# Gated cross-attention and MLP block: the value product moved ahead of the queries, the first half's queries and maxima by 128 tokens, the left-over scores in two row groups of 64, epsilon added on POOL

## The chip, the cores and the metric

One Trainium2 chip, all 8 cores, each with its own 512 tokens; nothing is exchanged between cores. The metric is device microseconds of the slowest core. The kernel before takes 57.82 us (median of three runs, 57.80 to 57.89).

## The reference

x is 4 x 1024 x 256, the context 77 keys of 256 channels for each batch, 16 heads of 16 channels, MLP width 1024.

```python
x = x + tanh(g_xattn[0]) * attention(layernorm(x), ctx, Wq, Wk, Wv, Wo)   # softmax(q k^T) v, no mask
x = x + tanh(g_ffn[0]) * mlp(layernorm(x), ternary(W1), b1, ternary(W2), b2)
# ternary(w) = clip(round(w / mean(abs(w))), -1, 1); mlp has an exact gelu between its products
```

## The kernel before

A core's 512 tokens are two halves (c = 0, 1) of 256 tokens, each of two subtiles (j = 0, 1) of 128 (`SUB`); 256 channels are two tiles h of 128 (8 heads each). The five engines have hand-written queues, in the order of the calls at the end of each engine's block; every dependency is a semaphore. Products that need accuracy split an f32 value into an f16 high part and an f16 low part (q_hi, q_lo; K_hi, K_lo; p_hi, p_lo; h_hi, h_lo).

Stages of a half: statistics and normalising on DVE (`statistics`, `variance`, `normalize`, L508 to L525) with the power -1/2 on POOL (`inverse_deviation`, L259); transposes on TensorE and a copy on ACT; queries (`query`, L753); score maxima: `max_scores` (L773, pairs of row groups of 64, 64 keys) and `leftover_max_scores` (L793, the 13 keys left over), reduced on DVE (`maxima` L549, `leftover_maxima` L556, `all_maxima` L562), transposed (`max_transposes` L809) and copied by ACT (`maxima_T` L391); then scores again, transposed: `pair_scores` (L817, four row groups of 32, 64 keys of two heads at a time) and `left_scores` (L841, one product of 128 x 104: 8 heads times 13 keys, most of it zeros from `kmask`), each with a `_shift` product that subtracts the maxima; exponentials on ACT (L395); `attend` (L868) against the values with a column of ones; division on DVE (`head_outputs` L581); output projection (`project` L907), residual (L591), second layer norm, MLP (`mlp_in`, `mlp_out`).

What sets the order around the change: TensorE's list L965 to L1079 is strict. Between the stages it holds `fill` and `keep_busy` calls (L715 to L726), products of ones into an idle bank. The value product (`values`, L763) stands behind the first half's maxima products, as its two accumulators lie in bank 6, which the query product of h = 0 also uses, so it waits for `q_lo_set[0]`. `context_rows` (L265) on POOL spreads the context for it; `values_copy` (L377) on ACT takes it out. The weights' mean magnitude is eight ACT passes (`weight_size` L382), summed by `weight_sum` (L861) and `weight_scale` (L602). SP's list of loads is x[0], Wk, x[1], Wq, Wv, W1, small, Wo, W2 (L211 to L219).

## Time and profile before

| what | us |
|---|---|
| median of three runs | 57.82 |
| the profiled execution, its own time | 57.68 |
| its span, slowest core (core 5) | 55.7 |
| spans of the other cores | 54.9 to 55.4 |
| TensorE busy | 50.5 (91%) |
| VectorE (DVE) busy | 40.6 (73%) |
| ScalarE (ACT) busy | 33.1 (59%) |
| GpSimd (POOL) busy | 17.1 (31%) |

TensorE's busy time holds the products of ones, which compute nothing that is used, so 91% is not its share of needed work. A merged row of a timeline or of the chain covers a run of equal instructions; its length ends with the last of them. Granted clock is 1.000 on every core.

### The profile page before, as it was taken

The page shows a single profiled execution, that of the slowest core. Times are in us where ns is not written, and L with a number is a line of the kernel's source. Part 1 is how long each engine was busy: PE and PEld are TensorE (multiplying, and loading weights), DVE is VectorE, ACT ScalarE, POOL GpSimd, SP SyncE. Part 2 cuts the span into 40 slices and gives each one's busy share as a digit, 9 for nine tenths or more (in the row PEclk, how much of TensorE's full clock was granted, in tenths as well). Part 3 has the DMA queues.
Part 4 walks back from the last instruction along what each step waited for, and adds up shares of the span by engine and source line. Part 5 has one row for each costly group of instructions (what it writes and reads, how often), then busy time and mean ns, then how long its engine had stood idle before and what let it go on. Part 6 is the DMA issues. An engine that isn't in the chain of part 4 may idle for free.

```text
span 55.7 us, 1322 instructions; the slowest of 8 cores (54.9 to 55.7 us)
## 1 busy us (share of the span) xinstructions
PE 50.5 (91%) x469; PEld 41.4 (74%) x469; DVE 40.6 (73%) x96; ACT 33.1 (59%) x75; POOL 17.1 (31%) x43
## 2 busy tenths in 40 slices
PE   1999999999999969799999997999999999999900
PEld 1999797848866637588996894788877889888600
DVE  3307498626997399999399599999999986385930
ACT  1804015239937789575989300699999999953000
POOL 3756508970087002500080004000610000496000
DMA  0499798989920000000000000000000000000072
GB/s 0 91 280 135 265 374 300 279 256 340 353 118 0 12 0 0 0 0 12 0 0 6 0 6 0 0 0 12 0 0 0 0 0 0 12 0 0 16 266 95
DMA packets 2022, 4.49 MB, mean 81 GB/s; under 512 B 224, under 2 KB 992, under 8 KB 1760
## 3 DMA queue, kind: packets, MB, share of 16 engines
q1 hardware_dynamic: 1872, 4.33, 25.3%
q10 hardware_dynamic: 144, 0.08, 0.8%
q8 instruction: 4, 0.07, 0.5%
q14 instruction: 2, 0.02, 0.1%
HBM read 3.89 MB, written 0.52 MB: 79 GB/s over the span
## 4 chain that ended last, share of the span: by engine, by line
PE 84%; DVE 8%; issue 2%; ACT 1%; DVEq 0%
PE psum L960 13%; PE psum L941 13%; PE psum L719 9%; PE psum L916 7%; PE psum L759 7%; PE psum L726 6%; PE psum L891 5%; PE psum L733 4%; PE psum L769 3%; PE psum L826 3%; PE psum L851 3%; PE psum L903 2%; PE psum L787 2%; PE psum L813 2%; PE psum L749 2%
## 5 line engine op out<-in xcount | busy, mean ns | idle before, releaser
L629 DVE TENSOR_TENSOR h_lo<-h_f,h_hi 128x512 f16<-128x512 f32 x8 | 6.1, 793 | 2.3 <-ACT h_hi L353 2.3
L432 ACT ACTIVATE h_f<-psum,small_s 128x256 f32<-128x256 f32 x16 | 7.1, 476 | 0.7 <-PE psum L941 0.6
L960 PE MATMUL psum<-W_t,h_hi 128*128 128x256 f16 x32 | 7.3, 272 | 0.1
L960 PE MATMUL psum<-W_t,h_lo 128*128 128x256 f16 x32 | 7.3, 272 | 0.0
L262 POOL TENSOR_TENSOR rstd<-var_eps,neg_half 128x2 f32<-128x2 f32 x4 | 3.2, 805 | 12.1 <-DVE var_eps L517 12.1
L401 ACT ACTIVATE probs<-psum 128x512 f32<-128x512 f32 (+1 forms) x10 | 5.6, 601 | 1.6 <-PE psum L857 1.0
L719 PE MATMUL psum<-ones 128*128 128x128 f32 x22 | 5.1, 428 | 1.2 <-DVE ones L640 1.2
L941 PE MATMUL psum<-x2T_lo,W_t 128*128 128x256 f16 x32 | 6.1, 273 | 0.0
L941 PE MATMUL psum<-x2T_hi,W_t 128*128 128x256 f16 x32 | 6.1, 273 | 0.0
L719 PEld LDWEIGHTS psum<-ones 128*128 128x128 f32 x22 | 4.8, 331 | 1.2 <-DVE ones L640 1.2
L726 PE MATMUL psum<-ones_h 128*128 128x256 f16 x31 | 5.1, 292 | 0.5 <-ACT probs L401 0.5
L553 DVE TENSOR_REDUCE nm_pair<-psum 128x16 f32<-128x1024 f32 x4 | 4.7, 1217 | 1.2 <-PE psum L787 1.2
L311 POOL TENSOR_TENSOR y<-x,b_g 128x512 f32<-128x512 f32 x2 | 2.9, 1495 | 7.4 <-ACT b_g L422 7.4
L388 ACT ACTIVATE w_mag<-W_s 128x512 f32<-128x512 f32 x8 | 5.0, 631 | 0.1
L304 POOL TENSOR_TENSOR p_lo<-probs,p_hi 128x512 f16<-128x512 f32 x2 | 2.3, 1161 | 9.0 <-ACT p_hi L353 9.0
L353 ACT ACTIVATE h_hi<-h_f 128x512 f16<-128x512 f32 x8 | 4.7, 633 | 0.0
L726 PEld LDWEIGHTS psum<-ones_h 128*128 128x128 f16 x31 | 3.3, 111 | 1.2 <-issue 0.7
L916 PE MATMUL psum<-Wo_s,oT 128*128 128x256 f32 x16 | 3.9, 386 | 0.0
L759 PE MATMUL psum<-xT,Wq_s 128*128 128x256 f32 x16 | 3.9, 386 | 0.0
L353 ACT ACTIVATE oT<-psum 128x256 f32<-128x256 f32 x4 | 1.4, 384 | 4.1 <-PE psum L903 4.1
L960 PEld LDWEIGHTS psum<-W_t,h_hi 128*128 128x128 f16 x32 | 3.1, 98 | 1.0 <-issue 0.6
L941 PEld LDWEIGHTS psum<-x2T_hi,W_t 128*128 128x128 f16 x32 | 3.1, 98 | 0.5
(125 smaller groups left out, 117.8 us busy)
## 6 DMA issues: line engine op xcount, KB each, us to landing
W_s<-W SPq DMA_DIRECT2D x2, 1024.0 KB, 10.7
x_s<-x SPq DMA_DIRECT2D x2, 256.0 KB, 4.6
out<-y SPq DMA_DIRECT2D x4, 128.0 KB, 1.8
Wk_s<-Wk SPq DMA_DIRECT2D x1, 256.0 KB, 4.9
Wq_s<-Wq SPq DMA_DIRECT2D x1, 256.0 KB, 6.1
Wv_s<-Wv SPq DMA_DIRECT2D x1, 256.0 KB, 6.0
Wo_s<-Wo SPq DMA_DIRECT2D x1, 256.0 KB, 10.2
small_s<-small SPq DMA_DIRECT2D x1, 133.0 KB, 9.7
```

The costliest lines, as they stand in the source:

```text
L353: nc.scalar.activation(dst, src, ACT.Copy).then_inc(done, 1)
L388: nc.scalar.activation(w_mag[:, :], flat(w_s)[:, i * W_PART:(i + 1) * W_PART], ACT.Abs, accum_out=wabs[:, w, i:i + 1]).then_inc(wabs_set, 1)
L401: nc.scalar.activation(probs[c][:r, g, :], s_bank[c][g][:r, :], ACT.Exp).then_inc(exp_done[c], 1)
L432: nc.scalar.activation(h_f[c][:, f, :], f_bank[n % 3][:, 0:TOK], ACT.Gelu, bias=b1[:, f:f + 1]).then_inc(gelu_done, 1)
L553: nc.vector.tensor_reduce(nm_pair[c][:, j, :], psum[:, b:b + 2, :].rearrange("p s (h m) -> p (s h) m", m=KP), AX_X, ALU.max, negate=True). ...
L629: nc.vector.tensor_tensor(h_lo[c][:, 2 * i:2 * i + 2, :], h_f[c][:, 2 * i:2 * i + 2, :], h_hi[c][:, 2 * i:2 * i + 2, :], ALU.subtract).the ...
L719: nc.tensor.matmul(idle_bank[:, 0:P], ones[:, :], ones[:, :], start=True, stop=True)
L726: nc.tensor.matmul(bank[b][:, 0:TOK], ones_h[:, 0:P], ones_h[:, :], start=True, stop=True)
L759: ins = nc.tensor.matmul(q_bank[c][h], Wq_s[:, k, h * P:(h + 1) * P], xT[c][:, k, :], start=(k == 0), stop=(k == KT - 1))
L916: ins = nc.tensor.matmul(wo_bank[c][j][:, 0:D], oT[c][:, k, j * P:(j + 1) * P], Wo_s[:, k, :], start=(k == 0), stop=(k == KT - 1))
L941: ins = nc.tensor.matmul(f_bank[n % 3][:, 0:TOK], W1_t[:, k, f * P:(f + 1) * P], part[c][:, k, :], start=(k == 0 and part is x2T_hi), stop ...
L960: ins = nc.tensor.matmul(y_bank[c][j][:, 0:D], part[c][:, f, cols], W2_t[:, f, :], start=(f == 0 and part is h_hi), stop=(f == FT - 1 and ...
```

## The change

It does six things.

1. Loads: Wv and Wq ahead of x[1]. The context rows are spread by ACT (three copies) instead of POOL (two); the value product is two calls in banks 0 and 1, woven with the first half's transposes, ahead of the queries.
2. The first half's transposes, token copies, queries, q_hi and q_lo go by 128 tokens (j) rather than by channel tile (h); all max products of j = 0 come first. `K_hi` on DVE stands behind the second half's statistics.
3. The left-over scores: KL_hi and KL_lo hold 4 heads x 13 keys and 12 zero columns, and each product becomes two of 64 rows x 64 columns. The maxima keep the old layout in a new tile KL_max, one more POOL operation. `hs_left` takes three ACT copies; `V_left` and the left-over exponentials have 128 rows.
4. Layer norms: per subtile, POOL adds epsilon and takes the power, so eight additions and eight powers on POOL stand where DVE had four additions and POOL four powers.
5. All p_hi copies on ACT (six; before, two there and four on DVE).
6. Fifteen fill products stand where there were 31, and the lists of ACT, DVE and TensorE are reordered, down to the MLP's (where the same products come in another order, with the fill of two ahead of them taken out).

```diff
-        xT_bank = bank[5]
+        xT_bank = [bank[5], bank[2]]
         q_bank = [[bank[6][:, 0:TOK], bank[7][:, 0:TOK]], [bank[7][:, 0:TOK], bank[7][:, TOK:2 * TOK]]]
-        v_bank = [bank[6][:, 0:D], bank[6][:, D:2 * D]]
+        v_bank = [bank[0][:, 0:D], bank[1][:, 0:D]]
         mx_first = [[0, 2], [6, 4]]
         ml_bank = [bank[4], bank[0]]
...
+            sp.dma_start(Wv_s[:, :, :], Wv).then_inc(in_wv, 16)
+            sp.dma_start(Wq_s[:, :, :], Wq).then_inc(in_wq, 16)
             sp.dma_start(x_s[1][:, :, :], x[1]).then_inc(in_x[1], 16)
-            sp.dma_start(Wq_s[:, :, :], Wq).then_inc(in_wq, 16)
-            sp.dma_start(Wv_s[:, :, :], Wv).then_inc(in_wv, 16)
             sp.dma_start(W1_s[:, :, :], W1).then_inc(in_w1, 16)
             sp.dma_start(small_s[:, :], small).then_inc(in_small, 16)
...
+                pool.wait_ge(mv_set[w][c], j + 1)
+                nc.gpsimd.tensor_tensor(var_eps[w][c][:, j:j + 1], mean_var[w][c][:, j, 1:2], eps[:, :], ALU.add
+                                        ).then_inc(ve_set[w][c], 1)
+                pool.wait_ge(ve_set[w][c], j + 1)
+                nc.gpsimd.tensor_tensor(rstd[w][c][:, j:j + 1], var_eps[w][c][:, j:j + 1], neg_half[:, j:j + 1], ALU.pow
                                         ).then_inc(rstd_set[w][c], 1)
-
-            def context_rows():
-
-                pool.wait_ge(in_ctx, 16)
-                for rows, keys_of, n in ((ctx_pair, slice(0, KP), 2), (ctx_left, slice(KP, NK), HH)):
-                    m = keys_of.stop - keys_of.start
...
             values(1)
             values_high_low()
             probs_low(0, 1)
             probs_low(1, 0)
-            inverse_deviation(1, 0)
-            inverse_deviation(1, 1)
+            inverse_deviation(1, 0, 0)
+            inverse_deviation(1, 0, 1)
...
-                copy(q_hi[0][:, h, :], q_bank[0][h], q_hi_set[0])
+            def first_tokens_T(j):
+                act.wait_ge(xT_done[0], j + 1)
+                copy(xT[0][:, :, j * P:(j + 1) * P], xT_bank[j][:, 0:KT * P].rearrange("p (k n) -> p k n", k=KT), xT_set[0])
+
+            def second_tokens_T():
+                act.wait_ge(xT_done[1], SUB)
+                copy(flat(xT[1]), xT_bank[0], xT_set[1])
+
+            def first_queries_high(j):
+                act.wait_ge(q_done[0], j + 1)
+                copy(q_hi[0][:, :, j * P:(j + 1) * P], q_bank[0][j].rearrange("p (h n) -> p h n", h=KT), q_hi_set[0])
 
             def second_queries_high():
                 act.wait_ge(q_done[1], KT)
...
@@ -438,38 +465,44 @@
 
             act.dma_start(ctx_s[:, :, :], ctx).then_inc(in_ctx, 16)
 
+            context_rows()
+            first_tokens_T(0)
+            keys_T()
+            values_copy(0)
+            first_tokens_T(1)
+            values_copy(1)
             selectors_copy()
-            keys_T()
-            tokens_T(0)
             first_queries_high(0)
             first_queries_high(1)
-            tokens_T(1)
+            second_tokens_T()
             weight_size(0, W1_s, in_w1, 0)
             weight_size(0, W1_s, in_w1, 1)
             weight_size(0, W1_s, in_w1, 2)
-            values_copy(0)
-            values_copy(1)
             second_queries_high()
             maxima_T(0)
             weight_size(0, W1_s, in_w1, 3)
+            gate_tanh()
             exponentials(0, LEFT)
             exponentials(0, 1)
             exponentials(0, 2)
             exponentials(0, 0)
+            exponentials(0, 3)
             probs_high(0, 1)
-            gate_tanh()
-            exponentials(0, 3)
+            probs_high(0, 2)
+            probs_high(0, 0)
+            maxima_T(1)
             weight_size(1, W2_s, in_w2, 0)
-            maxima_T(1)
-            weight_size(1, W2_s, in_w2, 1)
             exponentials(1, LEFT)
             exponentials(1, 0)
             exponentials(1, 1)
             probs_high(1, 0)
+            probs_high(1, 1)
             exponentials(1, 2)
+            output_T(0, 0)
+            probs_high(1, 2)
+            output_T(0, 1)
             exponentials(1, 3)
-            output_T(0, 0)
-            output_T(0, 1)
+            weight_size(1, W2_s, in_w2, 1)
             weight_size(1, W2_s, in_w2, 2)
             weight_size(1, W2_s, in_w2, 3)
             output_T(1, 0)
...
-            def variance(w, c):
-                for j in range(SUB):
-                    dve.wait_ge(st_set[w][c], j + 1)
-                    nc.vector.bn_aggr(mean_var[w][c][:, j, :], stats[w][c][:, j, :]).then_inc(mv_set[w][c], 1)
-                dve.wait_ge(mv_set[w][c], SUB)
-                nc.vector.tensor_scalar(var_eps[w][c][:, :], mean_var[w][c][:, :, 1], EPS, None, ALU.add
-                                        ).then_inc(ve_set[w][c], 1)
-
-            def normalize(w, c, src, dst):
-
-                dve.wait_ge(rstd_set[w][c], 1)
-                for j in range(SUB):
-                    nc.vector.tensor_scalar(dst[:, j, :], src[:, j, :], mean_var[w][c][:, j, 0:1],
-                                            rstd[w][c][:, j:j + 1], ALU.subtract, ALU.mult).then_inc(xn_set[w][c], 1)
+            def variance(w, c, j):
+                dve.wait_ge(st_set[w][c], j + 1)
+                nc.vector.bn_aggr(mean_var[w][c][:, j, :], stats[w][c][:, j, :]).then_inc(mv_set[w][c], 1)
+
+            def normalize(w, c, j, src, dst):
+
+                dve.wait_ge(rstd_set[w][c], j + 1)
+                nc.vector.tensor_scalar(dst[:, j, :], src[:, j, :], mean_var[w][c][:, j, 0:1],
+                                        rstd[w][c][:, j:j + 1], ALU.subtract, ALU.mult).then_inc(xn_set[w][c], 1)
 
             def pair_keys_high():
...
@@ -643,59 +672,63 @@
                 nc.vector.memset(nm[c][:, :, :, :], 0.0).then_inc(nm_zero, 1)
 
             statistics(0, 0, 0, x_s[0], in_x[0], 16)
+            variance(0, 0, 0)
             statistics(0, 0, 1, x_s[0], in_x[0], 16)
-            variance(0, 0)
-            normalize(0, 0, x_s[0], xn[0])
+            variance(0, 0, 1)
+            normalize(0, 0, 0, x_s[0], xn[0])
+            normalize(0, 0, 1, x_s[0], xn[0])
             statistics(0, 1, 0, x_s[1], in_x[1], 16)
+            variance(0, 1, 0)
+            keys_low()
             statistics(0, 1, 1, x_s[1], in_x[1], 16)
-            variance(0, 1)
+            variance(0, 1, 1)
+            normalize(0, 1, 0, x_s[1], xn[1])
             pair_keys_high()
-            keys_low()
-            normalize(0, 1, x_s[1], xn[1])
+            normalize(0, 1, 1, x_s[1], xn[1])
             first_queries_low(0)
-            leftover_maxima(0)
             first_queries_low(1)
             maxima(0, 0)
             maxima(0, 1)
+            leftover_maxima(0)
             all_maxima(0)
             second_queries_low()
             maxima(1, 0)
             maxima(1, 1)
-            probs_high(0, 2)
             leftover_maxima(1)
             all_maxima(1)
+            weight_scale(0)
             probs_low(0, 2)
-            probs_high(0, 0)
-            weight_scale(0)
+            nearest(0, W1_s, 0)
             probs_low(0, 0)
-            nearest(0, W1_s, 0)
             nearest(0, W1_s, 1)
+            ternary(0, W1_t, 0)
             head_outputs(0, 0)
             head_outputs(0, 1)
-            probs_high(1, 1)
-            probs_high(1, 2)
             probs_low(1, 1)
             probs_low(1, 2)
             residual(0, 0)
+            statistics(1, 0, 0, x2[0], x2_set[0], 1)
             residual(0, 1)
-            statistics(1, 0, 0, x2[0], x2_set[0], 1)
+            variance(1, 0, 0)
             statistics(1, 0, 1, x2[0], x2_set[0], 2)
-            variance(1, 0)
+            variance(1, 0, 1)
...
+                                           xT[1][:, k, :], start=(k == 0), stop=(k == KT - 1))
+                ins.then_inc(q_done[1], 1)
+
+            def values(i):
                 pe.wait_ge(in_wv, 16)
-                pe.wait_ge(ctx_set, 2)
-                pe.wait_ge(q_lo_set[0], 1)
-                for i, (rows, r) in enumerate(((ctx_pair, P), (ctx_left, LROWS))):
-                    for k in range(KT):
-                        ins = nc.tensor.matmul(v_bank[i][:r, :], rows[:, k, :], Wv_s[:, k, :],
-                                               start=(k == 0), stop=(k == KT - 1))
-                    ins.then_inc(v_done, 1)
+                if i == 0:
+                    pe.wait_ge(ctx_set, 1)
+                else:
+                    pe.wait_ge(ctx_set, 3)
+                    pe.wait_ge(pool_chain, N_CONST["sel"])
+                for k in range(KT):
+                    rows = ctx_left[:, k, :, :].rearrange("p s n -> p (s n)") if i else ctx_pair[:, k, :]
+                    ins = nc.tensor.matmul(v_bank[i], rows, Wv_s[:, k, :], start=(k == 0), stop=(k == KT - 1))
+                ins.then_inc(v_done, 1)
 
...
                     if q is q_lo:
-                        pe.wait_ge(q_lo_set[c], (h + 1, 1)[c])
-                    nc.tensor.matmul(o, K[:, h, :, :].rearrange("p a m -> p (a m)"), q[c][:, h, :],
-                                     start=(h == 0 and K is KL_hi and q is q_hi), stop=False, skip_group_check=True)
+                        pe.wait_ge(q_lo_set[c], (SUB, 1)[c])
+                    for s in range(2):
+                        rows = slice(64 * s, 64 * s + 64)
+                        nc.tensor.matmul(s_bank[c][LEFT][rows, h * TOK:(h + 1) * TOK], K[rows, h, :], q[c][rows, h, :],
+                                         start=(h == 0 and K is KL_hi and q is q_hi), stop=False, skip_group_check=True)
 
             def left_scores_shift(c, h):
-                pe.wait_ge(hs_set, 2)
+                pe.wait_ge(hs_set, 4)
                 pe.wait_ge(nmT_set[c], 1)
-                nc.tensor.matmul(s_bank[c][LEFT][:LROWS, h * TOK:(h + 1) * TOK],
-                                 hs_left[:, h, :, :].rearrange("p a m -> p (a m)"), nmT[c][:, :],
+                nc.tensor.matmul(s_bank[c][LEFT][:, h * TOK:(h + 1) * TOK],
+                                 hs_left[:, h, :, :].rearrange("p s n -> p (s n)"), nmT[c][:, :],
                                  start=False, stop=True, skip_group_check=True).then_inc(sl_done[c], 1)
 
...
@@ -963,47 +1017,50 @@
                         ins.then_inc(f2_done[c], 1)
 
             keep_busy(11)
-            fill(6, 0, (ones_set, 2))
+            fill(2, 0, (ones_set, 2))
             keys()
-            fill(2, 0, (ones_set, 2))
-            token_transposes(0)
-            fill(6, 0, (ones_set, 2))
-            query(0, 0)
-            query(0, 1)
+            values(0)
+            token_transposes(0, 0)
+            values(1)
+            token_transposes(0, 1)
+            first_query(0)
+            first_query(1)
             max_scores(0, 0, 0)
+            max_scores(0, 1, 0)
+            token_transposes(1, 0)
+            token_transposes(1, 1)
+            leftover_max_scores(0)
             max_scores(0, 0, 1)
-            token_transposes(1)
-            max_scores(0, 1, 0)
             max_scores(0, 1, 1)
-            leftover_max_scores(0)
-            values()
-            query(1, 0)
-            query(1, 1)
+            fill(3, 6, (q_lo_set[0], 1))
+            second_query(0)
+            second_query(1)
             pair_scores(0, 0)
+            pair_scores(0, 1)
             max_transposes(0)
             left_scores(0, 0)
             left_scores(0, 1)
             left_scores_shift(0, 0)
             left_scores_shift(0, 1)
+            pair_scores_shift(0, 0)
+            pair_scores_shift(0, 1)
             max_scores(1, 0, 0)
             max_scores(1, 1, 0)
-            pair_scores(0, 1)
-            pair_scores_shift(0, 0)
-            pair_scores_shift(0, 1)
             max_scores(1, 0, 1)
             max_scores(1, 1, 1)
-            fill(7, 1, (exp_done[0], 2))
+            fill(3, 1, (exp_done[0], 2))
+            attend(0, LEFT)
             leftover_max_scores(1)
-            attend(0, LEFT)
             weight_sum(0)
-            max_transposes(1)
             pair_scores(1, 0)
             pair_scores(1, 1)
+            max_transposes(1)
+            attend(0, 1)
+            fill(2, 3, (wsum_set[0], 1))
             left_scores(1, 0)
             left_scores(1, 1)
             left_scores_shift(1, 0)
             left_scores_shift(1, 1)
-            attend(0, 1)
             pair_scores_shift(1, 0)
             pair_scores_shift(1, 1)
             attend(0, 2)
@@ -1012,15 +1069,15 @@
             attend(1, LEFT)
             output_transposes(0, 0)
             output_transposes(0, 1)
-            fill(2, 0, (exp_done[1], 1))
+            attend(1, 0)
             project(0, 0)
             project(0, 1)
-            attend(1, 0)
             attend(1, 1)
             attend(1, 2)
+            attend(1, 3)
+            fill(2, 0, (exp_done[1], 1))
             weight_sum(1)
-            attend(1, 3)
-            fill(4, 0, (exp_done[1], 1))
+            fill(1, 0, (exp_done[1], 1))
             output_transposes(1, 0)
             fill(2, 0, (exp_done[1], 1))
             output_transposes(1, 1)
@@ -1036,42 +1093,41 @@
             mlp_in(0, 6)
             mlp_in(0, 7)
             x2_transposes(1)
-            fill(2, 2, (x2T_lo_set[0], 1))
```

The rest of the MLP's list is a permutation of `mlp_in` and `mlp_out` calls. After it, 19 calls of `mlp_out` stand behind `mlp_in(1, 7)`, before it 15.

## Rows read from the trace of the kernel before

**Rows 1.** The page: the span, and TensorE's busy time

```profile
span 55.7 us, 1322 instructions; the slowest of 8 cores (54.9 to 55.7 us)
PE 50.5 (91%) x469; PEld 41.4 (74%) x469; DVE 40.6 (73%) x96; ACT 33.1 (59%) x75; POOL 17.1 (31%) x43
```

**Rows 2.** The chain that ended last: start us, length us, what

```profile
1.16 5.07 PE psum L719 x22
...
8.35 0.44 PE psum L733 x4
...
12.99 1.79 PE psum L769 x8
...
18.14 0.53 PE psum L857 x2
...
19.00 0.44 PE psum L826 x12
...
32.09 0.48 DVE x L594
```

**Rows 3.** Groups by line, whole span: busy us, mean ns | idle before

```profile
L726 PE MATMUL psum<-ones_h 128*128 128x256 f16 x31 | 5.1, 292 | 0.5 <-ACT probs L401 0.5
...
L353 ACT ACTIVATE p_hi<-probs 128x512 f16<-128x512 f32 x2 | 1.3, 638 | 0.0
```

**Rows 4.** Timeline of TensorE, several stretches: start us, us, instruction [idle before]

```profile
9.47 1.99 PE L759 MATMUL psum<-xT,Wq_s 128*128 128x256 f32 x8
11.40 0.39 PE L787 MATMUL psum<-K_hi,q_hi 64*128 64x256 f16 x4
...
20.50 0.92 PE L726 MATMUL psum<-ones_h 128*128 128x256 f16 x7 [0.50 <-ACT probs L401]
...
24.21 0.28 PE L826 MATMUL psum<-q_lo,K_hi 32*128 32x256 f16 x4
24.42 0.31 PE L851 MATMUL psum<-q_hi,KL_hi 128*104 128x256 f16 x1
```

**Rows 5.** Timeline of DVE, the maxima and the layer norms

```profile
8.58 0.69 DVE L531 TENSOR_TENSOR K_hi<-kT_hi,mask 128x512 f16<-128x512 f16 x1 [0.15 <-ACT kT_hi L353]
...
9.42 1.12 DVE L524 TENSOR_SCALAR xn<-x_s,mean_var,rstd 128x256 f32<-128x256 f32 x2
...
13.87 2.35 DVE L553 TENSOR_REDUCE nm_pair<-psum 128x16 f32<-128x1024 f32 x2
16.25 0.86 DVE L568 TENSOR_TENSOR nm<-nm_pair,nm_left 128x64 f32<-128x64 f32 x2
...
22.54 0.76 DVE L568 TENSOR_TENSOR nm<-nm_pair,nm_left 128x64 f32<-128x64 f32 x2
...
34.81 0.73 DVE L524 TENSOR_SCALAR x2n<-x,mean_var,rstd 128x256 f32<-128x256 f32 x2
```

**Rows 6.** Loads: x_s and Wv on core 5, Wv on core 2 (last figure: us to landing)

```profile
DMA to landing us min/median/max: 3.7/4.6/5.5
...
Wv_s<-Wv SPq DMA_DIRECT2D x1, 256.0 KB, 6.0
...
Wv_s<-Wv SPq DMA_DIRECT2D x1, 256.0 KB, 7.0
...
2.64 0.43 SPq L215 DMA_DIRECT2D Wv_s<-Wv  x1
```

**Rows 7.** Timeline of ACT

```profile
11.51 0.38 ACT L353 ACTIVATE q_hi<-psum 128x256 f16<-128x256 f32 x1 [0.48 <-PE psum L759]
...
25.55 0.60 ACT L401 ACTIVATE probs<-psum 104x512 f32<-104x512 f32 x1 [0.80 <-PE psum L857]
```

**Rows 8.** Timeline of POOL: a small addition, and the power at two places

```profile
2.25 0.20 POOL L321 TENSOR_TENSOR mask<-kmask 128x4 f32<-128x4 f32 x1
...
5.77 0.70 POOL L262 TENSOR_TENSOR rstd<-var_eps,neg_half 128x2 f32<-128x2 f32 x1 [0.39 <-DVE var_eps L517]
...
39.51 1.14 POOL L262 TENSOR_TENSOR rstd<-var_eps,neg_half 128x2 f32<-128x2 f32 x1 [5.09 <-DVE var_eps L517]
```

231 lines of the change are left out of this document (132 added, 99 removed).

## The prediction

> **What bounds the kernel now.** I read the page first: the slowest core spans 55.7 us and TensorE is busy for 91% of it [rows 1]. That looks like a full engine. The grouped lines correct it: 31 products of ones, 256 columns wide, take 5.1 us [rows 3], and the chain starts with 22 passes of ones [rows 2]. So part of the busy time is padding, and the question is where TensorE works because it must and where it is kept warm while another engine finishes.
>
> The chain of waits, read next, runs almost entirely over TensorE. Three places matter. The value product (1.79 us) stands on it, between the first half's maxima products and the second half's queries [rows 2]. Meanwhile DVE reduces the maxima from 13.87 and has the last of them combined at 16.25 + 0.86 = 17.11 [rows 5]. Then come the shift products, and between the left-over shift (from 18.14) and the pair scores' own shift lie max products of the second half and a 0.44 us group of pair scores [rows 2]. The exponentials, and through them the rest of the first half, wait for these. Late in attention the chain leaves TensorE for the residual at 32.09 [rows 2] and the second layer norm, normalised at 34.81 + 0.73 = 35.54 [rows 5]. From there on it is the MLP on TensorE.
>
> **The change, part by part.** The sum is made on the profiled execution, 57.68 us with a span of 55.7; 1.98 us lie around the span and are not touched. The median of the runs stands 0.14 above that execution.
>
> *A. Up to the first half's maxima.* Ahead of the queries 12 fill products go; a product of 256 columns goes every 0.11 us or so at full speed (seven in 0.92, the first one's latency included [rows 4]) and up to 0.2 in the slow beginning, so 1.3 to 2.4 us go. The value product comes in for 1.79 [rows 2]. TensorE therefore reaches the queries at 9.47 - 1.3 (to 2.4) + 1.79 = 8.9 to 10.0; I take 9.7, nearest to the full-speed rows, against 9.47 [rows 4]. The queries keep 1.99 us: twice the passes, half the columns. Below that bound is nothing, as the columns are the same; above it twice the weight loads could cost some 0.2. The second q_hi copy, which ended at 11.51 + 0.38 = 11.89 [rows 7], comes out about level: the ACT copies now ahead of it (tokens in two pieces, two value copies, four selector copies) hold the first of them to about 11.5.
>
> What moves against this is x[1]. It was third in SP's list, landing 5.5 us after its issue, and is now fifth, where Wv was: issued at 2.64 and landed 6.0 us later, 8.64, on core 5, and 7.0 later, 9.64, on core 2 [rows 6]. On DVE K_hi (0.69 [rows 5]) is queued behind x[1]'s statistics and behind one normalise that waits for POOL. From the landing: statistics of a subtile, a pass of 256 columns like a normalise, 0.4; aggregation 0.2; POOL's addition 0.20 and power, 0.70 for two columns [rows 8] (one column costs between 0.2, a small operation, and 0.70; I take 0.55); normalise 0.4; K_hi 0.69. That is 2.45, so K_hi stands at 11.1 to 12.1, where it stood at 9.27 [rows 5]. The max products wait for the later of it and of q_hi. Then DVE has the other normalise and two low parts (0.4 each), the maxima 2.35, the left-over maxima (416 of 1024 columns of half of that, 0.5) and the combination 0.86 [rows 5]: ends at 11.5 + 0.8 + 3.7 = 16.0 with an early x[1], 12.1 + 1.2 + 3.7 = 17.0 with a late one, against 17.11. Gain 0.1 to 1.1. The slowest core counts; of the middle I take 0.5. TensorE is out of the way here: the second half's queries start before DVE ends, as the value product no longer stands ahead of them.
>
> *B. From there to the second half's exponentials.* From 17.11 the left-over shift started 1.03 later and took 0.53 [rows 2]; the pair shift (0.4) now follows at once, then 0.3 of max products, and DVE starts the second half's maxima at + 2.3: 2.35, 0.5 and 0.76 more make 5.95 to the second combination, where it was 22.54 + 0.76 - 17.11 = 6.19 [rows 5]. From the second combination to the left-over exponential it was 25.55 - 23.30 = 2.25 [rows 5, 7]. The second half's pair scores (24 products, twice the 0.44 group) now come ahead of the transposes, while TensorE waits for DVE; instead the left-over scores wait for ACT's copy. That leaves transposes and copy 0.8, left-over scores 0.66, shift 0.3 and a change of tile shape: 1.95. Gain 0.24 + 0.3, of which I count 0.4, since two changes of tile shape are added.
>
> The left-over scores are 12 products of 64 x 64 where 6 of 128 x 104 stood. If the two row groups run side by side, as the max products do (four start within 0.32, from 11.40 on, and pair scores pack four groups in 0.11 [rows 4]), the time is unchanged; if they don't, 0.66 more in each half. I take side by side. Going from 32-row groups to full ones, TensorE started 0.21 after the last start instead of 0.11 [rows 4]; each half adds one such change, 0.1 each, and that is in the 0.4. The Trainium skill (TensorEngine Tiling (Array Packing), Key Properties) says that a change of tiling mode drains TensorE; by that rule the split has a price and no gain on TensorE, and those 0.21 agree with it. Without the drain the sum would come to 56.0 instead of 56.2.
>
> *C. To the end of the second layer norm.* Three things shorten it: the fill of two ahead of the projections (0.22); behind the residual at 32.09 [rows 2] only one subtile's statistics (0.4) are left, since the first's are done while TensorE still projects, a gain of 0.35; the addition of epsilon leaves DVE, some 0.2 like the small addition on POOL [rows 8]. Together 0.77. The p_hi copies leave DVE and cost ACT 4 x 0.55 (two in 1.3, overlapped [rows 3]); on ACT they delay the last exponential and the weights' passes, hidden by 1.99 us of projection. On POOL each subtile now costs an addition and a power, 0.20 + 0.55; the second pair is hidden by the head outputs. If powers go at 1.14 as once beside DVE [rows 8], x2n comes 0.7 later and nothing is gained. I take 0.7.
>
> *D. MLP.* The fill of two goes (0.22), but the first `mlp_out` waits for h_lo, which hung on the second half's normalise before as well; nothing gained. 19 instead of 15 calls behind the last `mlp_in` leave ACT and DVE more room at the end. Nothing.
>
> Sum: 0.5 + 0.4 + 0.7 + 0 = 1.6; 57.68 - 1.6 = 56.1, and 56.2 against the median.
>
> **Rivals.** *x[1] late.* K_hi at 12.1 or later on the slowest core; A gives nothing: 57.82 - 1.1 = 56.7. For it: core 2's landing [rows 6]. Against: TensorE was ahead of core 5's on every other core (spans down to 54.9 [rows 1]), so a late load there meets a shorter chain. Chance 0.2.
>
> *POOL's powers beside DVE.* Of eight additions and eight powers, half stand in the second layer norms, beside passes of DVE: C gives nothing and the second half's norm holds the MLP up by some 0.3: 57.2. For it: 1.14 where elsewhere 0.70 [rows 8]. Chance 0.15. The Trainium skill (Advanced Engine Details and Errata, Mode Summary) has GpSimd and VectorE's two-port modes block each other on a shared port; the 1.14 row, beside a DVE pass of weights, agrees.
>
> *The row groups don't overlap.* 2 x 0.66 more: 57.5. Against: the max products' row. Chance 0.05.
>
> *TensorE's clock falls: slower.* Sixteen fills are gone, and TensorE will wait for K_hi, for DVE's maxima and for h_lo. In its first 5 us it runs at the lower level, 1.2 GHz: 22 passes of 128 columns take 5.07, 0.23 each, where four such transposes later take 0.44, 0.11 each [rows 2]. If it fell after a wait around 12 to 16 us, four us of work between there and the exponentials would cost up to 4 more: at half of that, 56.2 + 2 = 58.2. It decides from about 1.6 us of added work on. Against: 0.50 idle ahead of 20.50 was followed by full speed [rows 4], and no wait I expect is over 0.8. Chance 0.08.
>
> *The change yields more*, because TensorE finds nothing to wait for: A 1.1, B 0.5, C 0.8: 55.4. Chance 0.1. That leaves 0.42 for the forecast itself, 55.8 to 56.5.
>
> **How the numbers follow.** The likeliest is 56.2. The range 55.4 to 57.3 takes in late loads and slow powers, and leaves out the row groups, the clock and the far end. No change (within 0.2%, which is 57.70 to 57.94, about what a measurement can tell) needs two rivals together: 0.05. Slower by more: 0.09, the clock and a little for waits not seen. Faster: 0.86.
>
> **What would show it.** In the profile after: DVE's first combination ending at 16.0 to 17.0 (A), the second left-over exponential at 24.2 to 25.0 (B), x2n of the first half complete at 33.5 to 34.7 (C), and the MLP as long as before (D). K_hi should wait for x[1], with TensorE idle in front of the first max products. Left-over products starting 0.05 apart show side by side, 0.11 the contrary. Wrong would be: a power over 1 us ahead of x2n, transposes 0.2 apart in the middle (the clock), or TensorE waiting for ACT's p_hi copies.

## The result, and the profile after

The changed kernel takes 55.98 us (median of 4 runs, 55.7 to 56.65) against 57.83 (4 runs, 57.8 to 57.89): ratio 0.9662, interval 0.962 to 0.9704, so 1.85 us or 3.4% faster. The forecast was 56.2, range 55.4 to 57.3. An execution over 1.5% above the fastest of its kernel, whether or not a core's granted TensorE clock fell in it, is left out of the ratios, here and below. The kernels ran on several chips, each beside the kernel before, so differences between them are taken from the ratios: one microsecond is a ratio of 0.0173.

The page of the kernel after, slowest core (5), first the span and the busy time of each engine; it answers to [rows 1]:

```profile
span 54.2 us, 1353 instructions; the slowest of 8 cores (53.2 to 54.2 us)
PE 48.5 (90%) x473; PEld 40.5 (75%) x473; DVE 38.6 (71%) x88; ACT 35.7 (66%) x85; POOL 19.9 (37%) x59
...
PEclk9999999999999999999999999999999999999998
```

TensorE and DVE are each busy for 2.0 us less, ACT and POOL 2.6 and 2.8 more. The share of TensorE hardly moves, and the granted clock stays up. The profiled execution took 55.88 us, 1.68 of it around the span, where the kernel before had 1.98. So 0.3 of the 1.8 us between the two profiled executions lies outside the span. It is no accident of one execution: 1.96 on average lies around the span in the kernel before and 1.70 in b_eps, the smallest of the edits below. What it is stays open, and the prediction counted it as untouched. Where the 1.5 us of span went is read from landmarks, on core 5 in both kernels:

| stretch | before | after | gain | forecast |
|---|---|---|---|---|
| A: start to the first combination's end | 17.11 | 16.85 | 0.26 | 0.5 |
| B: to the second half's left-over exponential | 8.44 | 8.56 | -0.12 | 0.4 |
| C: to x2n of the first half complete | 9.99 | 8.84 | 1.15 | 0.7 |
| D: from there to the end | 20.16 | 19.95 | 0.21 | 0 |

The chain that ended last (start us, length us, what), against [rows 2]:

```profile
7.27 0.91 PE psum L815 x4
...
9.48 1.87 PE psum L794 x16
11.37 0.39 ACT q_hi L366
11.77 0.45 issue
12.22 0.41 PE psum L834 x4
...
14.15 1.74 PE psum L802 x8
...
19.28 2.36 DVE nm_pair L582 x2
...
24.10 0.84 PE psum L904 x12
```

L815 is the value product, now ahead of the queries (L794); the second half's queries (L802) start at 14.15, with only three products of ones (L759, 13.72) between them and the first half's max products. The "issue" of 0.45 is the wait for K_hi, as DVE's timeline says, which answers to [rows 5]:

```profile
9.52 0.43 DVE L543 BATCH_NORM_STATS2 stats<-x_s 128x6 f32<-128x256 f32 x1 [1.76 <-DMA x_s<-x]
...
11.43 0.69 DVE L559 TENSOR_TENSOR K_hi<-kT_hi,mask 128x512 f16<-128x512 f16 x1
...
13.07 2.34 DVE L582 TENSOR_REDUCE nm_pair<-psum 128x16 f32<-128x1024 f32 x2
...
15.99 0.86 DVE L597 TENSOR_TENSOR nm<-nm_pair,nm_left 128x64 f32<-128x64 f32 x2
...
22.27 0.73 DVE L597 TENSOR_TENSOR nm<-nm_pair,nm_left 128x64 f32<-128x64 f32 x2
...
29.61 0.69 DVE L607 TENSOR_TENSOR p_lo<-probs,p_hi 128x512 f16<-128x512 f32 x1 [0.34 <-ACT p_hi L366]
30.36 0.49 DVE L623 SCALAR_TENSOR_TENSOR x<-psum,tg,x_s 128x256 f32<-128x256 f32 x1
30.89 0.43 DVE L543 BATCH_NORM_STATS2 stats<-x 128x6 f32<-128x256 f32 x1
31.23 0.47 DVE L623 SCALAR_TENSOR_TENSOR x<-psum,tg,x_s 128x256 f32<-128x256 f32 x1
...
33.52 0.73 DVE L552 TENSOR_SCALAR x2n<-x,mean_var,rstd 128x256 f32<-128x256 f32 x2
```

The reader is to see three things. DVE waits 1.76 us for x[1], and K_hi hangs on what follows: it ends at 12.12, where TensorE's max products start at 12.22. The maxima start at 13.07 instead of 13.87, yet the first combination gains only 0.26, as the left-over maxima, ahead of them before, now stand behind them (0.58). And the two residuals are 0.87 apart with a statistics pass between; before it was 1.19, with none.

The exponential (ACT) and POOL beside the combinations, for [rows 7, 8]:

```profile
25.41 1.57 ACT L428 ACTIVATE probs<-psum 128x512 f32<-128x512 f32 x3 [0.96 <-PE psum L910]
```

```profile
16.05 0.72 POOL L304 TENSOR_TENSOR V_lo<-V_pair,V_hi 128x272 f16<-128x272 f32 x1
21.63 1.15 POOL L308 TENSOR_TENSOR p_lo<-probs,p_hi 128x512 f16<-128x512 f32 x1 [4.85 <-ACT p_hi L366]
...
32.14 0.55 POOL L268 TENSOR_TENSOR rstd<-var_eps,neg_half 128x1 f32<-128x1 f32 x1
...
37.77 0.93 POOL L268 TENSOR_TENSOR rstd<-var_eps,neg_half 128x1 f32<-128x1 f32 x1
```

POOL's V_lo ends at 16.77 and the first combination at 16.85; its low part ends at 22.78 and the second at 23.00. That coincidence becomes important below.

### The profile page after: what moved, and what is told of

It reads as the page before. It is cut to its first block, busy times and chain, and to the rows that moved or that the text cites. A ratio compares the mean times of both kernels' runs of the same rounds, so it can differ in the third digit from the quotient of the medians.

```text
span 54.2 us, 1353 instructions; the slowest of 8 cores (53.2 to 54.2 us)
## 1 busy us (share of the span) xinstructions
PE 48.5 (90%) x473; PEld 40.5 (75%) x473; DVE 38.6 (71%) x88; ACT 35.7 (66%) x85; POOL 19.9 (37%) x59
## 4 chain that ended last, share of the span: by engine, by line
PE 84%; DVE 8%; issue 2%; ACT 1%; DVEq 0%
PE psum L1014 13%; PE psum L995 13%; PE psum L752 9%; PE psum L944 9%; PE psum L969 7%; DVE nm_pair L582 4%; PE psum L794 3%; PE psum L815 3%; PE psum L802 3%; PE psum L904 3%; PE psum L759 3%; PE psum L956 2%; PE psum L765 2%; PE psum L834 2%; PE psum L777 2%
## 5 line engine op out<-in xcount | busy, mean ns | idle before, releaser
L428 ACT ACTIVATE probs<-psum 128x512 f32<-128x512 f32 x10 | 5.3, 603 | 1.1 <-PE psum L910 1.0
L265 POOL TENSOR_TENSOR var_eps<-mean_var,eps 128x1 f32<-128x1 f32 x8 | 1.8, 219 | 10.1 <-DVE mean_var L547 10.1
L268 POOL TENSOR_TENSOR rstd<-var_eps,neg_half 128x1 f32<-128x1 f32 x8 | 5.1, 637 | 0.6
L366 ACT ACTIVATE xT<-psum 128x256 f32<-128x256 f32 (+1 forms) x3 | 1.4, 455 | 5.2 <-PE psum L777 5.2
L543 DVE BATCH_NORM_STATS2 stats<-x_s 128x6 f32<-128x256 f32 x4 | 1.7, 417 | 3.8 <-DMA x_s<-x 3.8
L366 ACT ACTIVATE p_hi<-probs 128x512 f16<-128x512 f32 x6 | 3.5, 644 | 0.0
## 6 DMA issues: line engine op xcount, KB each, us to landing
W_s<-W SPq DMA_DIRECT2D x2, 1024.0 KB, 11.1
```

The lines of the kernel that those rows point to most:

```text
L268: nc.gpsimd.tensor_tensor(rstd[w][c][:, j:j + 1], var_eps[w][c][:, j:j + 1], neg_half[:, j:j + 1], ALU.pow).then_inc(rstd_set[w][c], 1)
L366: nc.scalar.activation(dst, src, ACT.Copy).then_inc(done, 1)
L428: nc.scalar.activation(probs[c][:, g, :], s_bank[c][g], ACT.Exp).then_inc(exp_done[c], 1)
```

## The experiments

Names with b_ start from the kernel before, names with a_ from the one after.

**b_nofill: were the products of ones a cost?** 23 of the 31 go.

```diff
-            fill(6, 0, (ones_set, 2))
             keys()
...
-            fill(6, 0, (ones_set, 2))
             query(0, 0)
...
-            fill(7, 1, (exp_done[0], 2))
+            fill(3, 1, (exp_done[0], 2))
```

> The kernel before with the fill products taken out that the change takes out (31 become 8), nothing else. Theory 1 (the fills ahead of the queries lie on the chain, the others stand in waits): the queries start some 1.1 us earlier and the first combination of maxima ends at about 16.0 instead of 17.1; 56.7 us. Rival (all fills stand in waits): 57.6 to 57.9. Rival (the clock): 58.5 or more, with transposes 0.2 us apart in the middle.

It took 59.79 (median of six, 58.04 to 61.12), against 57.88 before on that chip. The theory missed; the rival of the clock held. In each of the six executions at least one core had a mean granted clock of 0.970 or less, in none of the eleven of the kernel before beside it was a core below 0.991, and which cores fell changed from one execution to the next. In the profiled execution six cores had a mean granted clock of 0.991 or more and spans of 54.6 to 55.7, as before; core 5 had 0.970 and 57.1, core 2 0.941 and 58.0. Core 2 in stretches (us, busy time of each engine, then the granted clock):

```profile
20.00:22.00 2.00, 1.51 (x16) 1.38 (x14) 1.79 (x4) 2.00 (x7) 0.90 (x1) 1.00 0.00 0
22.00:24.00 2.00, 1.62 (x23) 0.99 (x27) 1.93 (x8) 1.03 (x5) 0.26 (x1) 0.61 0.00 0
24.00:26.00 2.00, 2.00 (x20) 1.57 (x12) 1.79 (x3) 0.18 (x2) 0.00 (x0) 0.53 0.00 0
26.00:28.00 2.00, 2.00 (x51) 1.77 (x50) 0.00 (x0) 1.57 (x3) 0.00 (x0) 1.00 0.03 8
...
34.00:36.00 2.00, 1.38 (x10) 0.78 (x9) 1.90 (x9) 0.38 (x1) 0.69 (x1) 1.00 0.00 0
36.00:38.00 2.00, 2.00 (x8) 1.77 (x8) 1.49 (x7) 1.19 (x3) 0.00 (x0) 0.53 0.00 0
38.00:40.00 2.00, 2.00 (x7) 1.50 (x7) 0.98 (x2) 1.28 (x2) 0.00 (x0) 0.62 0.00 0
```

The third figure from the right of each row is the clock. Near half, as from 24 to 26 and from 36 to 38, it is at the level of 1.2 GHz for most of the stretch. Ahead of the first fall TensorE (the second figure of a row) was busy for 1.51 us of 20 to 22, where the kernel before has 1.95 on this core, and ahead of the second for 1.38 of 34 to 36, for 2.00. Left-over products of 256 columns start 0.21 to 0.22 apart in the first fall (from 24.72 on), where they are 0.11 apart elsewhere. From the second combination to the exponential that core needs 3.80 us instead of 2.25. So the fills bought the clock and cost nothing: on the eight cores the queries started at 8.55 to 9.23 instead of 8.57 to 9.47, and where the clock did not fall the spans were the same. The change takes fills out as well, but puts real products in the place of twelve and keeps 15 where this kernel has 8.

**a_vlate2: the value product's place.** Back behind the max products, ones in its old place. ACT's copies of the values and POOL's passes over them move back with it.

```diff
             keys()
-            values(0)
+            fill(7, 0, (ones_set, 2))
             token_transposes(0, 0)
-            values(1)
+            fill(7, 0, (ones_set, 2))
...
             fill(3, 6, (q_lo_set[0], 1))
+            values(0)
+            values(1)
             second_query(0)
```

> The kernel after with its value product put back behind the first half's max products (two times seven products of ones in its old place, value banks and copies where they were before). By the place of the work on TensorE: the second queries end at 15.9 in the kernel after and the first combination on DVE at 16.85, so with 1.79 us more in front of them the queries end at 17.7 and the pair scores and the transposes of the maxima, which stand behind them, come 1.2 to 1.6 later: 57.2 to 57.6. Rival (the late value product only takes over time in which TensorE otherwise waits for DVE and runs ones, as in b_eps, whose first combination came at the same 16.5 to 17.2): 56.0 to 56.4, the value product's place is worth nothing.

57.38 us, ratio 0.9941 (0.9913 to 0.9969), 1.6 above the kernel after by the ratios and 1.4 by the medians: the first theory. DVE on core 1 of this kernel, with what it waited for:

```profile
15.74 0.36 DVE L597 TENSOR_TENSOR nm<-nm_pair,nm_left 128x64 f32<-128x64 f32 x2
18.07 0.69 DVE L576 TENSOR_TENSOR q_lo<-psum,q_hi 128x512 f16<-128x512 f32 x1 [1.97 <-ACT q_hi L366]
...
23.57 0.72 DVE L597 TENSOR_TENSOR nm<-nm_pair,nm_left 128x64 f32<-128x64 f32 x2
```

The first combination is even earlier (15.3 to 16.1 over the cores; it took 0.36 instead of 0.86, a difference that is taken up below), and between the two lie 8.19 us instead of 6.15: DVE is ready, and TensorE still has the queries of the second half to do. Stage A's landmark did not show what the move was worth; the wait was moved into stage B. In the kernel before, both engines were late together: the combinations were 6.19 apart with the value product (1.79) ahead of the second queries, as half of it ran under DVE's maxima.

**a_khi and a_x1fourth: what x[1] holds up.** K_hi ahead of x[1]'s statistics on DVE; x[1] ahead of Wq in SP's list.

```diff
+            pair_keys_high()
             statistics(0, 1, 0, x_s[1], in_x[1], 16)
...
             normalize(0, 1, 0, x_s[1], xn[1])
-            pair_keys_high()
```

> The changed kernel with K_hi on DVE ahead of the second half's statistics. Theory 1 (the max products wait for K_hi, which is queued behind x[1]): K_hi stands at 9.8 instead of 12.1, the first max products start at 11.4 to 11.8 instead of 12.2, and the first maxima on DVE some 0.5 us earlier; 55.5 us. Rival (DVE's work ahead of the maxima is the bound, in whatever order, since it starts when x[1] lands): maxima within 0.2 of 13.07, 55.9 to 56.0.

```diff
+            sp.dma_start(x_s[1][:, :, :], x[1]).then_inc(in_x[1], 16)
             sp.dma_start(Wq_s[:, :, :], Wq).then_inc(in_wq, 16)
-            sp.dma_start(x_s[1][:, :, :], x[1]).then_inc(in_x[1], 16)
```

> The kernel after with the load of x[1] one place earlier in SP's list, ahead of Wq's. Theory (stage A hangs on x[1]'s landing, from which DVE's statistics, K_hi and with it the first max products follow): the statistics start 0.3 to 0.6 earlier than 9.5, K_hi ends at 11.6 instead of 12.1, and the time is 55.6 (55.4 to 55.8). Rival (Wq then lands later and holds the queries back from 9.3, ACT's q_hi copies and the max products follow them): 56.0 to 56.3. If the second copy of q_hi on ACT (at 11.8) already ends the wait, nothing changes: 55.9 to 56.1.

a_khi took 56.88, ratio 0.9817 (0.9786 to 0.9847): 0.9 slower than after, where 55.5 was expected. On core 5 K_hi ended at 10.12 instead of 12.12 and TensorE's max products started at 11.61 instead of 12.22, but DVE's maxima started at 13.49 instead of 13.07: K_hi waited for ACT's kT_hi (1.66 us on core 5), and x[1]'s statistics and normalises, pushed back behind it, were what the maxima queued behind. The rival's reading held, that DVE's work ahead of the maxima is the bound and not K_hi alone, though not its time of 55.9 to 56.0. a_x1fourth took 56.13, ratio 0.9693 (0.9658 to 0.9728), level with after within its interval, where 55.6 was expected and its rival had 56.0 to 56.3: x[1] sooner, Wq later, queries at 9.5 to 10.5 instead of 8.9 to 9.9.

**a_whole: the row groups.** Left-over scores as six products of 128 x 128 a half instead of twelve of 64 x 64. KL_hi and KL_lo then need two POOL passes each, which stand behind K_lo's.

```diff
-                    for s in range(2):
-                        rows = slice(64 * s, 64 * s + 64)
-                        nc.tensor.matmul(s_bank[c][LEFT][rows, h * TOK:(h + 1) * TOK], K[rows, h, :], q[c][rows, h, :],
+                    nc.tensor.matmul(s_bank[c][LEFT][:, h * TOK:(h + 1) * TOK],
+                                     K[:, h, :, :].rearrange("p s n -> p (s n)"), q[c][:, h, :],
```

> The changed kernel with the left-over scores as whole products again (6 of 128 x 128 instead of 12 of 64 x 64 in each half), the key tiles with zeros where the other row group's channels are. Theory 1 (side by side, so the split costs one change of tile shape in each half and gains nothing on TensorE): 0.1 to 0.2 us in each half come back, 55.7 us. Rival (the split itself is worth something): 56.2 or more.

55.96, ratio 0.9663 (0.963 to 0.9697): no difference that shows, where 55.7 was expected. Its trace has 6.01 between the combinations (after: 6.15) and 2.19 from the second to the exponential (2.41). The first combination took 0.66 instead of 0.86, with other POOL passes beside it. From the start of the first maxima to the exponential that is 11.8 us instead of 12.3, but on its slowest core x[1] came in so late that the maxima started at 13.79 instead of 13.07. TensorE in the kernel after, then the same place in a_whole:

```profile
24.10 0.30 PE L904 MATMUL psum<-q_hi,KL_hi 64*64 64x256 f16 x2 [0.16 <-issue]
24.20 0.30 PE L904 MATMUL psum<-q_hi,KL_lo 64*64 64x256 f16 x2
...
24.87 0.50 PE L910 MATMUL psum<-nmT,hs_left 128*128 128x256 f32 x2
```

```profile
23.82 0.27 PE L903 MATMUL psum<-q_hi,KL_hi 128*128 128x256 f16 x1 [0.16 <-issue]
...
24.39 0.48 PE L910 MATMUL psum<-nmT,hs_left 128*128 128x256 f32 x2
```

Pairs of row groups start every 0.11: they do run side by side. But from the first left-over product to the shift it is 0.77 with pairs and 0.57 with whole ones. By the Trainium skill (TensorEngine Tiling (Array Packing), Key Properties) a change of tiling mode drains TensorE; the 0.20 agrees. Side by side buys nothing where a whole product takes the same 0.11.

**a_eps and b_eps: epsilon and power by subtile.** a_eps puts epsilon back on DVE and makes one power of both subtiles; b_eps gives the kernel before this part alone.

```diff
-                pool.wait_ge(mv_set[w][c], j + 1)
-                nc.gpsimd.tensor_tensor(var_eps[w][c][:, j:j + 1], mean_var[w][c][:, j, 1:2], eps[:, :], ALU.add
-                                        ).then_inc(ve_set[w][c], 1)
...
+                    nc.vector.tensor_scalar(var_eps[w][c][:, :], mean_var[w][c][:, :, 1], EPS, None, ALU.add
+                                            ).then_inc(ve_set[w][c], 1)
```

> The changed kernel with epsilon added on DVE and one power for both subtiles again, in the new order of the lists. Theory 1 (per subtile on POOL the second pair is hidden and DVE is spared): 0.1 to 0.4 us slower, 56.1 to 56.4. Rival (eight additions and eight powers cost more than they hide, above all beside DVE's two-port passes): 55.6 to 55.8.

> The kernel before with one part of the change alone: epsilon and power by subtile on POOL in both layer norms, each subtile's aggregation right behind its statistics on DVE; nothing else moved. Theory (most of part C's gain is this part: statistics of the first subtile under the projection, no epsilon pass on DVE, and the 0.5 us that the second residual lost behind the end of the projections): the stretch from the second half's left-over exponential to the end of the first half's second layer norm shrinks from 9.99 us to 9.1 to 9.3, the first combination comes about 0.2 earlier or level, and the time is 57.0 (56.7 to 57.2). If the extra POOL instructions eat it (the rival of the prediction, powers slowed beside DVE), 57.7 or more. If the 0.5 us lag has nothing to do with DVE's order, the second residual still starts 0.5 behind the projections' end and the time is 57.3 to 57.5.

b_eps came to 57.06, ratio 0.9863 (0.9835 to 0.9891), 0.8 faster than before, the time that was expected. The landmark missed: C is 9.62 instead of 9.99, not 9.1 to 9.3. Its residuals are 0.85 apart, D is 0.1 to 0.15 shorter, and about 0.26 of the gain lies outside the span. So the time came out for a reason that the theory did not have. a_eps came to a ratio of 1.0129 (1.0089 to 1.0169), 2.7 us above after and slower than the kernel before, where 0.1 to 0.4 was expected; in some executions a core's clock also fell, as in b_nofill. DVE on core 5 of a_eps:

```profile
11.04 0.17 DVE L543 TENSOR_SCALAR var_eps<-mean_var 128x2 f32<-128x2 f32 x1
12.01 0.43 DVE L549 TENSOR_SCALAR xn<-x_s,mean_var,rstd 128x256 f32<-128x256 f32 x1 [0.81 <-POOL rstd L265]
12.37 1.02 DVE L556 TENSOR_TENSOR K_hi<-kT_hi,mask 128x512 f16<-128x512 f16 x1
```

With x[1] fifth in the list, DVE has nothing left that could cover POOL's power: it waits 0.81 with K_hi queued behind the wait, and K_hi, now beside POOL's passes for the left-over keys and V_pair, takes 1.02 instead of 0.69. It ends at 13.39 instead of 12.12, and all of stage A is 0.75 later than in the kernel after; the second half's layer norm, 5.63 us behind the first instead of 4.90, has the power at 1.14 again. As these rows read, the late load and the split belong together: the wait of 0.81 comes at the place that the load's landing sets. The old load order without the split was not run in the new kernel.

**a_phi and b_eps_phi: the high-part copies.** a_phi puts four of the six back on DVE; b_eps_phi adds the move to ACT to b_eps.

```diff
             maxima(1, 1)
+            probs_high(0, 2)
             leftover_maxima(1)
             all_maxima(1)
-            weight_scale(0)
             probs_low(0, 2)
+            probs_high(0, 0)
+            weight_scale(0)
...
             head_outputs(0, 1)
+            probs_high(1, 1)
+            probs_high(1, 2)
             probs_low(1, 1)
```

> The kernel after with four of the six high-part copies of the probabilities back on DVE and each half's low parts split as they are in the kernel after; the places are those of the kernel before. Theory (the copies left DVE where it was late: behind the head outputs two of them, 1.06 us, stand ahead of the low parts and the first residual, and two in the second half's maxima): the first residual on DVE comes 0.5 to 0.9 later than 30.4, the second combination 0.5 later, and the time is 56.9 (56.5 to 57.2). Rival (DVE had the room, as the prediction had it, which gave this move no gain): 55.9 to 56.2.

> The kernel before with two parts of the change: epsilon and power by subtile on POOL (as in b_eps, which came to 57.06), and the six high-part copies of the probabilities on ACT with the DVE and ACT order of the kernel after around them (putting four of them back on DVE cost the kernel after 1.2 us). Value product, first queries by feature block, left-over scores and fills as before. Theory (the gain is DVE's: the two parts add up to all of it, 0.8 + 1.2, and the value product's new place brings nothing): 55.8 to 56.1; the second combination comes 0.15 to 0.4 sooner behind the first than 6.19, the second half's left-over exponential to x2n is 9.0 to 9.2 instead of 9.62. Rival (the parts in stage A of the prediction, value product ahead and queries by 128 tokens, carry 0.5 or more, and the copies' price in a_phi came from the new order alone, through the fill that waits for DVE's weight scale): 56.5 to 56.9.

a_phi: 57.16, ratio 0.9877 (0.9847 to 0.9906), 1.2 above after by the ratios, at the upper end of the theory. TensorE in a_phi:

```profile
23.45 0.41 PE L860 MATMUL psum<-ident,nm 128*128 128x128 f32 x2 [0.63 <-DVE nm L593]
24.59 0.38 PE L759 MATMUL psum<-ones_h 128*128 128x256 f16 x2 [0.44 <-DVE wsum L630]
24.90 0.30 PE L904 MATMUL psum<-q_hi,KL_hi 64*64 64x256 f16 x2
```

A copy in DVE's list delays the second combination by 0.2, and another stands ahead of the weight scale, for which the two products of ones ahead of the left-over scores wait: from combination to exponential 2.78 us instead of 2.41. Behind the head outputs stand two copies (1.09): C is 9.25 instead of 8.84. Counted from the exponential the first residual comes only 0.12 later, and the rest of the 0.41 is the second residual, 1.15 behind the first instead of 0.87. Sum 1.0 of the 1.2.

b_eps_phi fell: 58.17, ratio 1.0085 (1.0056 to 1.0114), 1.3 slower than b_eps where 1.1 faster was expected. The same move, another sign. DVE and TensorE on core 6:

```profile
22.59 1.24 DVE L576 TENSOR_TENSOR nm<-nm_pair,nm_left 128x64 f32<-128x64 f32 x2
...
34.39 0.26 DVE L593 RECIPROCAL rz<-psum 128x16 f32<-128x16 f32 x1 [1.02 <-PE psum L903]
```

```profile
33.50 0.39 PE L877 MATMUL psum<-wabs,ones 128*128 128x4 f32 x2 [0.50 <-ACT w_mag L397]
```

The copies push ACT's weight passes back, and the weight sum, which in the old order stands ahead of the last attend group, waits 0.50 for them, with the attend products and the head outputs behind it (C 10.3 instead of 9.62). The kernel after has that sum behind the last attend group; b_eps_phi with the sum moved there was not run. And ACT's first copy, put behind the last exponential, sets POOL's low part going just as DVE starts the combination, which then takes 1.24 us instead of 0.76. So of the 1.3 about 0.7 is in C and 0.5 is the combination.

**a_whole_x1, a_clear, a_clear_both: the combination beside POOL.** The combination is two passes of 128x64. Over the traces the two took between 0.36 and 1.25 together. a_clear makes POOL wait for it; a_whole_x1 joins a_whole and a_x1fourth; a_clear_both adds to that the wait and a POOL low part that is done before the second combination.

```diff
             pair_keys_low()
+            pool.wait_ge(nm_set[0], SUB)
             values(1)
```

```diff
             exponentials(0, 0)
+            probs_high(0, 1)
             exponentials(0, 3)
-            probs_high(0, 1)
...
-            weight_sum(0)
             pair_scores(1, 0)
             pair_scores(1, 1)
+            weight_sum(0)
```

> The kernel after with the left-over scores as six whole 128 x 128 products a half and the load of x[1] ahead of Wq's. Alone each came out level with the kernel after (55.96 and 56.13), while the traces of the first showed 0.13 and 0.2 less between the two combinations and from the second to the exponential. Theory (those 0.35 are real and hidden by the spread of the landings of x[1]): 55.6 to 55.8 and the two stages again 6.0 and 2.2. Rival (the work between is given back before the end, or the spread of the loads is all that is seen): 55.9 to 56.2.

> The kernel after with one wait more on POOL: the left-over values and V_hi, V_lo start once DVE has combined the first half's maxima. It tests a reading of the traces: the same two combinations took 0.36 us where POOL ran nothing at their start (a_vlate2), 0.86 in the kernel after, 0.72 to 0.76 and 1.24 (b_eps_phi) beside POOL's passes, and they end 0.08 to 0.22 behind the POOL pass that runs beside them. Theory (the pass on POOL holds the second combination up): the first half's combination takes 0.36 instead of 0.86 on core 5 and its like, the transposes behind it come 0.25 to 0.45 sooner (TensorE's pair scores end just before), POOL's values have 4 us to spare before the first attend product, and the time falls by 0.2 to 0.4 from 55.98: 55.7. Rival (the combination's length has another cause, or the values on POOL come too late and the first attend product waits): still 0.7 or more, 56.0 or above.

> The kernel a_whole_x1 (whole left-over products, x[1] ahead of Wq; 55.31) with the same wait on POOL, and for the second combination ACT's first high part ahead of the last exponential of the first half, so that POOL's low part ends before the combination starts, and the weight sum on TensorE behind the second half's pair scores. Theory: both combinations take 0.36, the second one's end comes 0.3 sooner, together with the first 0.5 to 0.6: 54.8 (54.6 to 55.0). Rival (the second half's combination is early but the fill that waits for DVE's weight scale, behind the moved weight sum, holds TensorE): 55.1 to 55.4.

The combinations in a_clear, core 5, and in a_clear_both, core 2:

```profile
15.55 0.36 DVE L598 TENSOR_TENSOR nm<-nm_pair,nm_left 128x64 f32<-128x64 f32 x2
...
21.67 0.73 DVE L598 TENSOR_TENSOR nm<-nm_pair,nm_left 128x64 f32<-128x64 f32 x2
```

```profile
16.41 0.36 DVE L599 TENSOR_TENSOR nm<-nm_pair,nm_left 128x64 f32<-128x64 f32 x2
...
22.13 0.36 DVE L599 TENSOR_TENSOR nm<-nm_pair,nm_left 128x64 f32<-128x64 f32 x2
```

On all eight cores the combination that POOL was kept from took 0.36, and the one that it was not kept from 0.72 or 0.73. So the mechanism is shown. Its price is another matter: a_clear took 55.93, ratio 0.9665 (0.9633 to 0.9696), level with after. The first combination ended 0.5 sooner counted from the start of its maxima, but the transposes behind it then waited for TensorE's own pair scores, and up to the second combination 0.15 to 0.2 was left. a_whole_x1 took 55.31, ratio 0.9583 (0.9552 to 0.9613), below even its theory's 55.6: as the traces read, it has the 0.5 us that a_whole had between maxima and exponential, without the late x[1] of a_whole's slowest core. a_clear_both took 55.11, ratio 0.9519 (0.9481 to 0.9557), between its theory (up to 55.0) and the 55.4 of its rival: from the start of the first maxima to the second combination 9.0 us instead of the 9.6 of a_whole_x1, of which 0.15 is given back before the exponential (2.34 instead of 2.19). It is the fastest of the kernels here, 0.9 us below the kernel after by its median, on another chip, and 0.8 by the ratios, whose intervals do not touch. Between it and a_whole_x1 they do, so what the kept-clear combinations themselves bring there (0.2 by the medians, 0.4 by the ratios) is at the edge of the noise.

## Why the prediction came out, step by step

**A** was priced at 0.5 (0.1 to 1.1) and gave 0.26. K_hi hangs on x[1] as was said, but a_khi shows that DVE's whole list behind the landing is the bound. K_hi ended at 12.12, the late end of the 11.1 to 12.1; the combination at 16.85, within 16.0 to 17.0. The queries started at 9.32 for 9.7, and b_nofill shows that the term behind it was wrong: without the 12 products of ones the queries start no sooner, so nothing was to be gained by taking them out. The left-over maxima took 0.58 for 0.5, and by a_clear 0.5 of the combination's 0.86 is POOL's doing. What the step also did not see is that the value product's place is worth 1.6 us in the new order (a_vlate2) and shows between the combinations, not ahead of the first: "TensorE is out of the way here" was right, and what stands behind it depends on it.

**B** failed: 0.4 was forecast, -0.12 came, and the exponential was at 25.41, outside 24.2 to 25.0. The combinations were 6.15 apart, not 5.95. The term for transposes, copy, left-over scores, shift and change of shape was 1.95 and measured 2.41: transposes to the first left-over product 1.10 for 0.8, since the left-over scores now wait for ACT's copy with only 12 small products (`attend(0, 1)`) and two of ones to cover it, where 24 pair-score products stood; the products 0.77 and the shift 0.54 for 0.66 and 0.3. Of that the split into row groups is 0.2 in this stretch and 0.14 ahead of it (a_whole), more than the 0.1 for each half that was counted.

**C** had the right mechanism in part and the wrong size: 1.15 for 0.7, with x2n complete at 34.25 as forecast (33.5 to 34.7). The statistics under the projection and the epsilon off DVE gave 0.37 in b_eps for the 0.55 counted, and the fill counted at 0.22 is gone. The high-part copies were counted at nothing ("delay the last exponential and the weights' passes, hidden by 1.99 us of projection"). That term was mis-sized: they are worth 0.41 in C and 1.2 in the whole (a_phi). Nor is the cover that the step named there in every order: in the old one, with the weight sum ahead of the last attend group, C gets 0.7 longer by the same move and the whole 1.3 (b_eps_phi).

**D**, forecast at nothing, gave 0.21; b_eps shows 0.1 to 0.15 of it, the second half's norm by subtile. On core 5 POOL's powers were 0.55 to 0.62, and 0.93 and 0.72 in the second half's second norm, so their rival had its cause in part and not its price. The row groups overlapped. The clock stayed up. Its rival was given 0.08, and b_nofill, a_eps and two of seven executions of a_phi show that it was near. The prediction took the slow first 5 us (0.23 for each pass) for the lower level; the granted clock of the kernel before reads 1.00 there, so no row shows that the clock made them slow, as the halved rows of b_nofill do for theirs.

So the total was forecast well (1.6 for 1.85), partly by luck: within the span it was 1.5, in which B missed and C and D made up for it, and 0.3 came from outside the span, where nothing was forecast. The prediction also took the parts as a sum. They are not: the copies gain 1.2 in the new order and cost 1.3 in the old, the split norm gains 2.7 in the new and 0.8 in the old, the value product's place is worth 1.6 in the new; the kernel after gains 1.85 in all.

Open stays why the second residual in the kernel before came 1.19 behind the first: with a statistics pass between them it was 0.84 to 0.87 in the other kernels, but 1.15 in a_phi. Open is also what the 0.26 us outside the span are. Of a_eps's 2.7 us the landmarks of core 5 account for 2.1 (a span of 56.3 instead of 54.2); its slowest core, 1, has 56.7, which makes 2.5.

## What to carry to other kernels

Price each moved operation at nothing only after looking at which instruction stands behind its cover in every queue: here the same copies gained 1.2 in one order and lost 1.3 in the other, 0.7 of it behind one weight sum and 0.5 beside a POOL pass. Where a load goes later, look at what then waits behind it with nothing to cover it; that the late load and the split norm need each other is what the rows suggest, not what a run has shown. And a short DVE pass with two inputs in SBUF is worth keeping clear of POOL, if what waits for it has nothing else to do.

## What the hardware showed

DVE's combination (two inputs and an output in SBUF) takes 0.36 us with POOL at rest and up to 1.25 beside it. In the kernel after the two ended 0.08 and 0.22 behind POOL's pass. K_hi went from 0.69 to 1.02 in a_eps. The maxima, whose input is in PSUM, took 2.34 to 2.36 in every kernel, beside POOL or not. By the Trainium skill (Advanced Engine Details and Errata, Mode Summary) the second SBUF port of VectorE is shared with GpSimd, and instructions in two-port modes and GpSimd's block each other; the Trainium skill (VectorE: DVE Perf Modes, Two Vector instructions with no wait between them) has the second of two SBUF inputs read through that same interface. The rows agree with a shared port, and that the pass with two SBUF inputs is held up while the one from PSUM is not fits the second page.

The granted clock can fall in the middle of a kernel whose TensorE is busy for 87% of the span: with 23 fills gone it did so on core 2 between 22 and 26 us and between 36 and 40 us, for the greater part of each stretch (0.61 and 0.53, then 0.53 and 0.62 in its rows), and cost that core about 3 us.
